# A two-layer gated attention and expert kernel: value products of the second attention over 128 rows instead of 77

### What does this kernel compute?

```python
# x: (2, 1024, 256); ctx_1024: (2, 77, 256)
x = x + tanh(g_xattn[0]) * L0_xattn(ctx_1024, layernorm(x), ...)   # differential attention, 32 half heads
x = x + tanh(g_ffn[0])   * L0_ffn(layernorm(x), ...)               # 3 of 8 experts for each batch element
x = x + tanh(g_xattn[1]) * L1_xattn(layernorm(x), ctx_1024, ctx_1024, Wq, bq, Wo, bo)
x = x + tanh(g_ffn[1])   * L1_ffn(layernorm(x), w_gate, w_up, w_down)

def L1_xattn(Q, K, V, Wq, bq, Wo, bo):       # 16 heads of 16 channels, 77 keys
    q, k, v = (split_heads(a @ Wq + bq) for a in (Q, K, V))
    attn = softmax(einsum('bhqd,bhkd->bhqk', q, k) / sqrt(16))
    out = einsum('bhqk,bhkd->bhqd', attn, v)
    return merge_heads(out) @ Wo + bo
```

### What does the change do?

The value products of the second attention read all 128 rows of the probabilities and of V, as those of the first attention do. So that the rows beyond the 77 keys are zero, GpSimd clears rows 64 to 127 of the four buffers at the end of the experts: the two that lie over HF after VectorE's last read of it, and the two that held HH and HL half by half, after TensorE's last two expert products. The first four exponentials of the second attention wait for these clears instead of for the last expert product.

```diff
@@ GpSimd
+                elif kind == "zone_end":
+                    pool.wait_ge(rstd_ready, sum(NORMS.index(s) < NORMS.index(("norm", ATT1, 3)) for s in NORMS))
+                    pool.wait_ge(hl_ready, ZSTEPS)
+                    pool.memset(PB2[1][1][64:P, :, :], 0.0).then_inc(pb_set, 1)
+                    pool.memset(PB2[1][0][64:P, :, :], 0.0).then_inc(pb_set, 1)
+                    for s in range(2):
+                        pool.wait_ge(y_done, ZSTEPS - 1 + s)
+                        pool.memset(PB[0][64:P, s, :], 0.0).then_inc(pb_set, 1)
+                        pool.memset(PB[1][64:P, s, :], 0.0).then_inc(pb_set, 1)
+                    pool.wait_ge(pb_set, 10)
@@ ScalarE, attend
                     if a == 1 and n < A0_UNITS + 4:
-                        act.wait_ge(y_done, ZSTEPS)
+                        act.wait_ge(pb_set, (9, 10, 10, 10)[n - A0_UNITS])
@@ TensorE, attend_values
-                rows = slice(0, P) if a == 0 else slice(0, S)
                 for i in range(2):
-                    p = probs(2 * q + i)[rows, :, :].rearrange("s i (t q r) -> s i t q r", t=TT, r=32)
+                    p = probs(2 * q + i)[:, :, :].rearrange("s i (t q r) -> s i t q r", t=TT, r=32)
...
-                        v = VALL[a][rows, at_v:at_v + 32]
+                        v = VALL[a][:, at_v:at_v + 32]
```

### Where does the old version spend its time?

The page is one execution under the profiler, slowest core; times in us unless marked ns, Lnnn a source line. Parts: engine busy times, 40 slices in busy tenths (PEclk is TensorE's granted clock), DMA queues, the critical chain, the costliest instruction groups (busy, mean ns, idle before and its releaser), DMA issues.

```text
span 686.5 us, 10256 instructions
## 1 busy us (share of the span) xinstructions
PE 618.3 (90%) x3676; PEld 475.1 (69%) x3676; DVE 369.2 (54%) x817; ACT 370.7 (54%) x631; POOL 142.9 (21%) x212
## 2 busy tenths in 40 slices
PE   2699888988699999999999999999888889999996
PEld 2475455554378788888888787787566757888885
DVE  6677667767583534425546435534478545343332
ACT  4326757556875746546657435545766574243232
POOL 9633265243650000000000000001256121000000
PEclk9769999999999999999999999999999689999999
DMA  7321120112021030210303330000253000000000
GB/s 228 97 72 26 26 64 11 49 49 95 1 93 63 0 123 0 81 44 0 124 21 73 81 135 2 2 0 2 55 178 95 2 2 1 1 31 1 32 31 31
DMA packets 21969, 34.66 MB, mean 50 GB/s; under 512 B 4640, under 2 KB 13216, under 8 KB 21920
## 3 DMA queue, kind: packets, MB, share of 16 engines
q1 hardware_dynamic: 19648, 30.51, 14.2%
q0 software_dynamic: 1984, 3.44, 2.2%
q10 hardware_dynamic: 288, 0.07, 0.0%
HBM read 18.93 MB, written 2.10 MB: 31 GB/s over the span
## 4 chain that ended last, share of the span: by engine, by line
PE 77%; DVE 9%; POOL 5%; ACT 5%; issue 4%; DVEq 0%; ACTq 0%; POOLq 0%
PE SC L1167 28%; PE PV L1167 26%; PE PV L1187 5%; PE SC L1302 4%; PE AUX L1167 4%; PE AUX L1274 4%; DVE NM L1051 2%; DVE O L1059 2%; ACT XN L760 2%; PE AUX L1230 2%; PE PV L1274 1%; DVE ST L969 1%; POOL RSTD L630 1%; POOL QG L659 1%; PE AUX L1352 1%
## 5 line engine op out<-in xcount | busy, mean ns | idle before, releaser
L911 DVE TENSOR_TENSOR HL<-HF,HH 128x512 fp32r<-128x512 f32 x120 | 83.7, 697 | 154.1 <-ACT HH L857 153.8
L815 ACT ACTIVATE PB<-SC 77x1024 f32<-77x1024 f32 x96 | 94.4, 1015 | 46.2 <-PE SC L1302 45.9
L857 ACT ACTIVATE HH<-PV 128x512 fp32r<-128x512 f32 x96 | 57.3, 597 | 66.7 <-PE SC L1167 66.7
L852 ACT ACTIVATE HF<-PV 128x512 f32<-128x512 f32 x96 | 57.4, 597 | 54.9 <-PE PV L1167 53.0
L630 POOL TENSOR_TENSOR RSTD<-RSTD,NHALF 128x4 f32<-128x4 f32 x16 | 17.4, 1089 | 321.8 <-DVE RSTD L982 321.7
L1167 PE MATMUL PV<-XH,WAH 128*128 128x512 f32 x192 | 77.7, 405 | 1.1 <-DVE O L1059 1.1
L1167 PE MATMUL SC<-HH,WBH 128*128 128x512 f32 x192 | 76.2, 397 | 0.0
L1167 PE MATMUL SC<-HH,WBL 128*128 128x512 f32 x192 | 75.7, 394 | 0.0
L1167 PE MATMUL PV<-XL,WAH 128*128 128x512 f32 x192 | 75.3, 392 | 0.0
L1167 PE MATMUL PV<-XH,WAL 128*128 128x512 f32 x192 | 75.3, 392 | 0.0
L1167 PE MATMUL SC<-HL,WBH 128*128 128x512 f32 x192 | 74.9, 390 | 0.0
(11 more groups left out here) (231 smaller groups left out, 1207.0 us busy)
## 6 DMA issues: line engine op xcount, KB each, us to landing
QG<-QH SPq DMA_DIRECT2D x96, 64.0 KB, 2.0
WSA<-in_wa SPq DMA_DIRECT2D x6, 1024.0 KB, 5.0
WSB<-in_wb SPq DMA_DIRECT2D x12, 512.0 KB, 6.9
QG<-QL SPq DMA_DIRECT2D x48, 64.0 KB, 2.0
X<-in_x SPq DMA_DIRECT2D x4, 512.0 KB, 6.2
QG<-QH POOLq DMA_DIRECT2D x32, 64.0 KB, 2.2
out_x<-X SPq DMA_DIRECT2D x4, 512.0 KB, 2.6
QG<-QL POOLq DMA_DIRECT2D x16, 64.0 KB, 2.2
```

Of the source, the lines that this page charges most:

```text
L815: act.activation(probs(n)[0:S, :, :], SC[0:S, n % 2, :, :], ACT.Exp, scale=SCALE[a]).then_inc(exp_done, 1)
L852: act.activation(HF[s % 2][:, :], PV[:, s % 2, :], ACT.Gelu_apprx_tanh)
L857: act.activation(HH[s % 2][:, :], PV[:, s % 2, :], ACT.Gelu_apprx_tanh).then_inc(act_done, 1)
L911: return dve.tensor_tensor(dst, raw, hi.bitcast(F32), ALU.subtract)
```

### How long did it take before?

| | |
|---|---|
| Time, median of 3 runs | 688.55 us (688.33 to 688.72) |
| Profiled execution, its own time | 690.06 us |
| Its span in the profile | 686.5 us |
| TensorE matmul busy | 618.3 us (90%) |
| VectorE busy | 369.2 us (54%) |
| ScalarE busy | 370.7 us (54%) |
| GpSimd busy | 142.9 us (21%) |
| Mean granted TensorE clock | 0.967 |
| Share of the chain that ended last | PE 77%, DVE 9%, POOL 5%, ACT 5%, issue 4% |

### What was predicted before the run?

The prediction took TensorE at half clock in two stretches of the second attention as the bound. Rows and clears cost zero; 2.7 to 3.6 us plus about 1 us saved, some 4 us, gave 684.5 us, range 679.0 to 689.2 us.

### What happened to the run time?

Run time stayed within half a per cent, down by 0.4%.

The kernel after takes 687.14 us (median of 20 runs), the kernel before, in 20 runs beside it, 689.3 us. The ratio is 0.996, with a 95% interval of 0.9943 to 0.9976: faster by 0.4%, or 0.004 x 689.3 = 2.8 us (the two medians themselves lie 2.2 us apart). Single executions of either kernel spread over several us (682.64 to 690.76 us after, 686.59 to 693.94 us before), so one trace shows where time goes in that execution, and only all runs together show how much.

The account below looks back on a forecast made before the run.

Parts of the forecast that it names:

- the forecast's own largest saving: Second attention: both slow stretches run wholly at full clock, saving 5.5 us and 3.2 us, at most 8.7 us.
- The second attention loses time to two stretches at half clock: Second attention, after thin TensorE work: clock 0.50 over 534 to 545 us and 0.55 over 558.3 to 565.5 us.
- More rows cost a product nothing: Value products of the second attention: time goes by columns, not rows, so the direct term is zero.
- The clears are off the path: GpSimd's added clears end near 485.2 us, before the first exponential at 488.62 us, so their term is zero.
- The rows bring the clock back sooner, and the falls stay: Second attention: fuller products shorten the slow stretches, saving 2.7 to 3.6 us in the first, about 1 us in the second.
- Each us at half is worth 0.5 us: Second attention's slow stretches: TensorE carries them alone, so 11.00 us at half would need about 5.5 us at full clock.
- The base: Whole kernel: the time before the change, 688.55 us, from which the forecast saving was taken.
- The strongest way to the other side: A moved phase makes the clock fall once more, 11 us at half: 688.55 + 5.5 = 694 us; chance of slower 0.12.

### Why was the prediction right, and where its sum was off?

The main cause of the 0.4%: value products of the second attention that read 128 rows keep TensorE at half clock for less time, and they cost no more than products of 77 rows. The mean granted clock is 0.9641 in 22 runs of the kernel before and 0.9692 in 20 of the kernel after, that is (0.0051/0.5) x 687 us = 7.0 us less at half clock, and in the two traces the time at half within 480 to 580 us fell from 20.5 to 13.7 us. Undoing the rows and keeping the clears gave 1.0008 (0.9991 to 1.0025) of the kernel before, against 0.996 (0.9943 to 0.9976) with the rows. Reading only 32 rows there made the kernel slower, 1.006 (1.0031 to 1.009), and 77 rows in the first attention too gave 1.0097 (1.006 to 1.0134). With 128 rows that hold ones in place of the zeros the kernel took 0.9951 (0.993 to 0.9972). How the rows bring this about, and whether it is those of the probabilities or those of V, which always changed together, stays open.

The forecast was 684.5 us, 4 us less, in a range of 679.0 to 689.2 us; measured were 687.14 us, and by the ratio 2.8 us less. The lower end of the range lies 0.85 us below what the forecast's own largest saving allows (688.55 - 8.7 = 679.85 us); no step of it gives the difference. Step by step:

- *The second attention loses time to two stretches at half clock.* Right. The trace before has 13.6 us at 0.50 from 531.7 us on, with TensorE busy for 11.51 us of it, and 6.8 us after 558 us; the forecast priced 11 us of the first. With surplus matmuls in the two thin stretches ahead of them and the 77 rows kept, the kernel took 0.9957 (0.9937 to 0.9976).
- *More rows cost a product nothing.* Right: 272/273/297 ns (least, median, greatest) at 77 rows and the same at 128, in windows where the clock stayed at 1.00.
- *The clears are off the path.* Right: they took 481.52 to 485.23 us, and the first exponential started at 489.19 us after the same 2.04 us wait for its scores as before. Clears alone left the time as it was.
- *The rows bring the clock back sooner, and the falls stay.* The sum is right, its division is not shown. In the two traces the first stretch kept its place and went from 13.6 to 6.8 us, half, as the lower end of the forecast had it; with ones in the surplus rows it was 6.7 us, with the clears alone 13.6 us. But it was 6.7 us as well in the kernel with 77 rows in both attentions, so no single trace shows that the rows shorten this stretch. For the second, the forecast took about 2 us off its time at half; in the trace after it stayed at 6.8 us, and with ones it was 3.4 us, against 6.7 to 10.2 us in the four kernels that read 77 or 32 rows there without filled stretches. The kernel before and the two kernels with 128 rows have no fall between 480 and 530 us in their traces, while all four other variants, with 77 or 32 rows, have one or two there, from 492 to 520 us; fewer falls may thus be a part of the mean gain that the forecast left out, which a few traces can neither show nor size.
- *Each us at half is worth 0.5 us.* This is the term that was mis-sized. It took TensorE's busy time in the stretches before as a sign that it alone carries them. It does at half clock; at full clock other engines' work ends last for a part. In the trace before, the path from 533.79 us to the value step at 545.45 us was TensorE's throughout; in the trace after, it left TensorE for VectorE's transpose and its followers from 540.62 to 542.61 us, so that 6.8 us less at half saved 11.66 - 9.40 = 2.3 us, 0.33 us each. From the end of the experts to the gated network it was 87.68 - 85.94 = 1.7 us for 6.8 us, 0.26 each, and 3.2 us for 10.3 us, 0.31 each, with ones in the rows. Over all runs it is 2.8/7.0 = 0.4 by the ratio and 2.2/7.0 = 0.3 by the medians. The forecast's amount of time at half, about 8 us less, was near the 7.0 us measured; 7.0 x 0.4 instead of 8 x 0.5 is the difference between 2.8 and 4 us.
- *The base.* The forecast started from 688.55 us, the median of three runs; the 20 runs beside the kernel after gave 689.3 us. That puts another 0.75 us between 684.5 and 687.14 us.

The strongest way to the other side, one more fall of 11 us at half from a moved phase, can't be excluded for single runs: the kernel after has one of 690.76 us at a mean clock of 0.957 and one of 682.64 us at 0.980, with the same program. No trace of the longer one was kept; over all 20 runs this way did not win.

The Trainium skill, "TensorE: Matmul & The Clock Gate", section "What's actually happening", has the clock set "based on how busy the PE has been recently". The trace before agrees for the two falls: TensorE was busy for 1.75 us of 528 to 534 us, and for none of 556 to 558 us. The return does not follow busy time alone: from 534 to 545 us TensorE was busy for all 11.00 us, and the clock stayed at 0.50. And busy time did not rise with the change (616.2 us against 618.3 us), while the mean clock did, and fell when fewer rows were read. Here the measurement decides: the rows that the matmuls read count as well.

### What carries over to other kernels?

When TensorE stays at half clock although it is busy, look at how many rows its matmuls read: padding products of few rows with zero rows against zero weights cost nothing in time and gave 0.4% here, as long as the clears fit into another engine's idle time. To price the clock, don't halve TensorE's busy time in the slow stretch; ask what ends last once TensorE is twice as fast, which here left 0.3 to 0.4 us for each us at half. And since the mean clock of one program ran from 0.957 to 0.980 from run to run, such a change needs tens of runs and the clock of each, not one trace.

### What did the runs show of the hardware?

- Rows that a matmul reads weigh on the granted clock even if they hold zeros and meet zero weights: mean clock 0.969 with 128 rows against 0.964 with 77 in the kernel before and 0.962 with the clears alone; 128 rows of ones did the same (0.9951 against 0.996, intervals overlapping, mean clock 0.970).
- A kernel that reads less was slower: with 32 rows a product took 268 instead of 273 ns, and the kernel 4 us more by the ratio (1.006), at a mean clock of 0.955 against 0.964.
- The same code in the first attention stood at half clock for 3.4 us in one traced execution and for 17.0 us in another (the variant with ones, whose first attention is unchanged). In the second attention, with 77 rows, the first slow stretch took 13.6 us in one trace and 6.7 us in another. A single trace of such a kernel can thus hide or feign a gain of the size found here.
